# A decoder layer on one core: attention of all batches as one stream of 16 head groups, then everything up to the top-2 choice as one pipeline over eight half batches

**Profiler page.** One profiled execution on the slowest core, in us unless ns is written; L12 is line 12 of the kernel. 1 busy time (PEld: TensorE's weight loads), 2 busy tenths in 40 slices (PEclk: granted clock), 3 DMA queues, 4 the chain that ended last, 5 costly groups with the idle time before them and its releaser, 6 DMA issues.

```text
span 1723.3 us, 27042 instructions
## 1 busy us (share of the span) xinstructions
PE 1422.0 (83%) x7580; PEld 970.4 (56%) x7581; DVE 858.6 (50%) x2633; ACT 645.5 (37%) x1327; POOL 247.4 (14%) x296
## 2 busy tenths in 40 slices
PE   4789998757999876799997579998618999999990
PEld 3445555534555554355555345555517888888870
DVE  3576543756565275655527576552563333333325
ACT  2125454212455521155552115554233333333323
POOL 5000000303000030300003030000051222222224
PEclk9669899866899996599998759999658999999995
DMA  4922210292221029222102832213151111111118
GB/s 139 232 50 38 38 40 2 110 177 71 38 38 40 1 110 171 76 38 38 28 14 98 159 99 38 38 40 146 50 171 47 52 50 51 49 50 51 52 37 295
DMA packets 87665, 131.92 MB, mean 77 GB/s; under 512 B 14881, under 2 KB 46753, under 8 KB 87393
## 3 DMA queue, kind: packets, MB, share of 16 engines
q1 hardware_dynamic: 73872, 100.91, 25.2%
q0 software_dynamic: 7936, 24.20, 3.8%
q10 hardware_dynamic: 5744, 5.43, 1.0%
HBM read 70.34 MB, written 40.98 MB: 65 GB/s over the span
## 4 chain that ended last, share of the span: by engine, by line
PE 58%; DVE 21%; issue 6%; DMA 5%; SPq 4%; POOL 2%; ACT 2%; DVEq 1%; ACTq 0%; POOLq 0%
PE ps L952 12%; PE ps L661 9%; PE ps L939 7%; DVE nmax L1142 7%; PE ps L676 7%; PE ps L662 6%; PE ps L640 6%; DMA kas<-scr_k 4%; PE ps L619 3%; DVE own_block L1151 3%; DVE nmax L1139 2%; SPq L503 2%; PE ps L960 2%; PE ps L665 1%; SPq L487 1%
## 5 line engine op out<-in xcount | busy, mean ns | idle before, releaser
L1010 ACT ACTIVATE pT<-ps 128x512 f32<-128x512 f32 (+3 forms) x768 | 365.1, 491 | 521.1 <-PE ps L665 391.5
L640 PE MATMUL ps<-kas,qs 96*128 96x512 f32 (+2 forms) x768 | 272.9, 451 | 91.0 <-DVE nmax L1151 43.6
L661 PE MATMUL ps<-qs,kas 97*128 97x512 f32 (+2 forms) x768 | 325.2, 424 | 0.3
L662 PE MATMUL ps<-qs,kbs 96*128 96x512 f32 (+2 forms) x768 | 278.2, 362 | 0.0
L1142 DVE TENSOR_REDUCE nmax<-ps 128x1 f32<-128x512 f32 (+3 forms) x256 | 227.2, 888 | 35.3 <-PE ps L640 33.0
L640 PEld LDWEIGHTS ps<-kas,qs 96*128 96x128 f32 x768 | 152.7, 236 | 158.4 <-DVE nmax L1151 94.0
L661 PEld LDWEIGHTS ps<-qs,kas 97*128 97x128 f32 x768 | 154.2, 201 | 141.1 <-ACT pT L1010 107.9
L1151 DVE CUSTOM_DVE_ANT_0 own_block<-ps,tri_q,nmax 128x128 f32<-128x128 f32 x448 | 149.5, 350 | 78.2 <-DVE nmax L1142 55.8
L676 PE MATMUL ps<-pT,vaug 128*17 128x512 f32 (+3 forms) x1536 | 160.9, 499 | 0.0
L662 PEld LDWEIGHTS ps<-qs,kbs 96*128 96x128 f32 x768 | 152.9, 199 | 6.4
L432 POOL TENSOR_TENSOR rstd<-ve,nhalf 128x4 f32<-128x4 f32 x16 | 16.3, 1020 | 931.5 <-DVE ve L1189 931.5
(11 more groups left out here) (197 smaller groups left out, 1856.7 us busy)
## 6 DMA issues: line engine op xcount, KB each, us to landing
xb<-xs SPq DMA_DIRECT2D x72, 129.0 KB, 2.1
scr_q<-stg SPq DMA_DIRECT2D x16, 512.0 KB, 3.2
scr_k<-stg SPq DMA_DIRECT2D x16, 512.0 KB, 3.3
qs<-rs SPq DMA_DIRECT2D x32, 256.0 KB, 7.5
kas<-rs SPq DMA_DIRECT2D x32, 256.0 KB, 7.2
qs<-scr_q SPq DMA_DIRECT2D x64, 128.0 KB, 5.1
kas<-scr_k SPq DMA_DIRECT2D x64, 128.0 KB, 5.9
kbs<-scr_k SPq DMA_DIRECT2D x64, 128.0 KB, 3.6
```

The lines of the kernel that those rows point to most:

```text
L640: ins = pe.matmul(ps[:, slot + bank, 0:n_k], qs[0:KROWS, g % 2, h, i * P:(i + 1) * P], kas[0:KROWS, g % 2, h, k0:k0 + n_k], start=True, st ...
L661: pe.matmul(o, kas[:, g % 2, h, j * P:(j + 1) * P], qs[:, g % 2, h, w0:q1], start=True, stop=False)
L662: ins = pe.matmul(o, kbs[:, h, j * P:(j + 1) * P], qs[0:KROWS, g % 2, h, w0:q1], start=False, stop=not diag)
L1010: act.activation(pT[:, u % 3, h, 0:q1 - q0], ps[:, s2_bank(n), q0 - w0:q1 - w0], ACT.Exp, scale=ATT_SCALE).then_inc(s_exp, 1)
```

**Timings so far.**

- three timed executions: 1716.98, 1729.35, 1732.63 us (median 1729.35)
- span of the profiled execution: 1723.3 us (its own time is not recorded apart from the three above)
- busy, share of the span: TensorE 1422.0 us (83%), VectorE 858.6 (50%), ScalarE 645.5 (37%), GpSimd 247.4 (14%)
- granted TensorE clock, in tenths, 40 slices: 9669899866899996599998759999658999999995
- TensorE busy, in tenths, 40 slices: 4789998757999876799997579998618999999990

**Computes.**

```python
c_kv = x @ W_kv_down                                   # 256 -> 128
k_rope = rotary(c_kv @ W_k_rope); q_rope = rotary(x @ W_q_rope)
k, v, q = c_kv @ W_k_up, c_kv @ W_v_up, x @ W_q        # 16 heads of 16
scores = (q k^T + q_rope k_rope^T) / sqrt(48), causal
x1 = layernorm(x + softmax(scores) v @ W_o)
s = (x1 @ q_w^T + q_b)(ctx @ k_w^T + k_b)^T / 16, masked to -1e9
x2 = layernorm(x1 + softmax(s)(ctx @ v_w^T + v_b))
probs = softmax(x2 @ Wr^T); the top 2 of 8, weights divided by their sum
y = sum of the two experts: (silu(x2 w1_e) * (x2 w3_e)) @ w2_e * weight
out = layernorm(x2 + y)
```

**Modification.** Attention runs as one stream of 16 groups (4 batches x 4). The next batch's projections, in units of half a batch, are dealt between the score units of its first three groups, beside the maxima of group G+1; the first four maxima units of group G+2 come at the end of group G. The outputs of the heads are saved to DRAM unnormalised, with their denominators. The causal mask is no longer a matmul: GpSimd's affine_select writes zeros into the probabilities of the diagonal block, and one VectorE instruction masks and reduces a whole row of scores for the maxima. The two spare score banks at the end of a group are gone, probabilities have four buffers instead of three, and the value products come in pairs of steps. Output projection to top-2 runs after the stream, over eight half batches, each engine with its own order of stages; heads' outputs are loaded already turned, denominators spread over the head's rows, the residual is added by a matmul with the identity, and the norms move to ScalarE, normalising, low parts and mask factors to GpSimd. Expert weights are loaded during this pipeline. The experts and the last pass are as before.

```diff
+PROJ_IN = (("x0", "c0", "q0", "k0"), ("r0", "v0", "x1", "c1"), ("q1", "k1", "r1", "v1"), ())
+COST = {"x": 2.6, "q": 2.6, "k": 2.6, "c": 1.6, "r": 2.6, "v": 1.6, "t": 0.8}
+AHEAD = 4
+BEGIN, END = 1, 37
+AHEAD_AT = 43
+def side_of(G):
+    b, g = divmod(G, NG)
+    main = []
+    if G + 1 < NGB:
+        units = [("s", G + 1, n) for n in range(AHEAD, N_S1)]
+        extra = [(name[0], b + 1, int(name[1])) for name in PROJ_IN[g]] if b + 1 < B else []
+        gap = len(units) // (len(extra) + 1)
+        for m, unit in enumerate(units):
+            main.append(unit)
+            if m % gap == gap - 1 and m // gap < len(extra):
+                main.append(extra[m // gap])
+        main.append(("t", G + 1, 0))
+    costs = [unit_cost(it[2]) if it[0] == "s" else COST[it[0]] for it in main]
+    placed, so_far = [], 0.0
+    for it, cost in zip(main, costs):
+        placed.append((BEGIN + int((END - BEGIN) * so_far / sum(costs)), it))
+        so_far += cost
+    if G + 2 < NGB:
+        placed += [(AHEAD_AT + n, ("s", G + 2, n)) for n in range(AHEAD)]
+    return placed
...
+            def zero(G, u):        # GpSimd
+                for h in range(0, HG, 2):
+                    pool.wait_ge(s_exp, U * HG + h + 2)
+                    pool.affine_select(pT[:, U % DEEP_P, h:h + 2, 0:P], pT[:, U % DEEP_P, h:h + 2, 0:P],
+                                       pattern=[[0, 2], [1, P]], compare_op=ALU.is_ge, fill=zero_later, base=0,
+                                       channel_multiplier=-1).then_inc(s_sel, 1)
...
-                    if diag:
-                        ins = pe.matmul(o[:, q0 - w0:q0 - w0 + P], idb, mask_k, start=False, stop=True)
...
+                for G in range(NGB):   # TensorE
+                    pe.wait_ge(s_mx, (G + 1) * 16)
+                    klow_here(G, 0)
+                    for u in range(N_PV):
+                        U = G * N_PV + u
+                        if u == 8:
+                            klow_here(G, 1)
+                        for h in range(HG):
+                            s2_unit(G, u, h)
+                            for k, _ in SIDE[G]:
+                                if k == u * HG + h:
+                                    side(m)
+                                    m += 1
+                        if u % 2 == 0 and U >= 2:
+                            pv_step(U - 2)
+                            pv_step(U - 1)
...
+                for H in range(NH2 + 1):   # TensorE, after the stream
+                    if H < NH2:
+                        xscores(H)
+                    if H + 1 < NH2:
+                        attn_out(H + 1)
+                    if H < NH2:
+                        turn_probs(H)
+                    if H >= 1:
+                        logits(H - 1)
+                    if H < NH2:
+                        xvalues(H)
+                    if H + 1 < NH2:
+                        turn_x1(H + 1)
+                    if H >= 2 and H % 2 == 0:
+                        counts(H // 2 - 1)
...
-                            dve.tensor_reduce(nmax[:, k:k + 1], both[:, 0:i * P], AX.X, ALU.max).then_inc(s_rest, 1)
...
-                            ins = dve.tensor_tensor_reduce(own_block[:, s1_at(g, n) % 2, m, :], both[:, at_:at_ + P], tri_q[:, :], 1.0,
-                                                           col if i > 0 else CAUSAL, ALU.add, ALU.max, col)
+                        ins = dve.tensor_tensor_reduce(own_scores, own_scores, tri_w[:, T - n_k:T], 1.0, CAUSAL, ALU.add, ALU.max, col)
...
+                for H in range(2):         # GpSimd, after the stream
+                    normalise(H)
+                    att_low(H)
+                    mask_factors(H)
+                    if H == 0:
+                        power(0, 0)
+                for H in range(NH2 + 1):
+                    if H >= 1:
+                        power(1, H - 1)
+                    if H + 1 < NH2:
+                        power(0, H + 1)
+                    if H + 2 < NH2:
+                        normalise(H + 2)
+                        att_low(H + 2)
+                        mask_factors(H + 2)
+                    if H >= 3:
+                        scatter((H - 3) // 2, (H - 3) % 2)
+                scatter(B - 1, 0)
+                scatter(B - 1, 1)
...
+                def invert(H):             # VectorE
+                    dve.reciprocal(den[:, H % 2, :, :], den[:, H % 2, :, :]).then_inc(s_rec, 1)
```

More of the change, by code:

```diff
@@ L31 @@
 NH, HD, DR, DC = 16, 16, 32, 128
-NS, NSP = 77, 96
+NS = 77
 E = 8
@@ L40 @@
 W_ROW = D + 2
+HB = NT // 2
+NH2 = 2 * B
 KROWS = 2 * (HD + DR)
@@ L52 @@
 W_COLS = 1984
[L55 to L61, removed]
+NGB = B * NG
 S1_UNITS = ([(i, (h, h + 1)) for i in range(NT // 2) for h in range(0, HG, 2)]
@@ L160, in layer @@
[L160 to L169, removed]
+        assert top[0] <= lasting + 32768
@@ L452, in batch, with scatter @@
+                def scatter(b, hf):
+                    if hf == 0:
+                        pool.wait_ge(s_meta, b * 2 + 2)
+                        pool.wait_ge(s_x2b, b + 1)
+                        pool.wait_ge(s_slot, b * 2 + 2)
+                        hold(b)
+                    for t in range(hf * HB, (hf + 1) * HB):
                         for k, rows in enumerate((x2, x2b)):
                             pool.indirect_dma_start(
-                                out=xs[:, :], out_offset=bass.IndirectOffsetOnAxis(slots[:, k, t:t + 1], 0),
@@ new lines, in _ @@
+                load_x(1, 0)
+                for h in range(2):
+                    save_parts("q", 0, h)
+                    save_parts("k", 0, h)
+                for h in range(2):
+                    load_heads(0, h)
+                load_heads(1, 0)
+                load_klow(0, 0)
+                load_heads(1, 1)
+                load_klow(0, 1)
+                place_maxima(0)
+                for G in range(NGB):
+                    scores_period(G)
+                save_heads_out(NGB - 1)
@@ new lines, in load_w13 @@
+                def load_w13(n):
+                    w = (w1, w3)[n % 2]
+                    sp.dma_start(w13l[:, n // 2, n % 2, :, :].bitcast(F32), w[n // 2].rearrange("(c p) f -> p c f", p=P)
+                                 ).then_inc(s_wst[n], 16)
+                for H in range(NH2):
+                    load_out(H)
+                    if H >= 2:
+                        for n in range((H - 2) * 3, min((H - 1) * 3, 2 * E)):
+                            load_w13(n)
+                sp.wait_ge(s_t9, NH2)
@@ L615, in _, with products @@
             def _(pe):
-                def products(outp, terms, last=True, first=True):
+                def products(outp, terms, first=True):
                     for n, (a, w) in enumerate(terms):
-                        ins = pe.matmul(outp, a, w, start=first and n == 0, stop=last and n == len(terms) - 1)
+                        ins = pe.matmul(outp, a, w, start=first and n == 0, stop=n == len(terms) - 1)
                     return ins
@@ new lines, in _, with turn @@
+                pv_step(NGB * N_PV - 2)
+                pv_step(NGB * N_PV - 1)
+                turns = [0]
+                def turn(src, ready, H):
+                    pe.wait_ge(ready, (H + 1) * HB)
+                    if turns[0] > 0:
+                        pe.wait_ge(s_turned, turns[0])
+                    turns[0] += 1
+                    for c in range(2):
+                        for t in range(HB):
+                            ins = pe.transpose(ps[:, 2 + c, t * P:(t + 1) * P], src(t)[:, c * P:(c + 1) * P], idf[:, :])
+                    ins.then_inc(s_turn, 1)
@@ new lines, in attn_out @@
+                def attn_out(H):
+                    p = H % 2
+                    if H >= 1:
+                        pe.wait_ge(s_n1, H * HB)
+                    pe.wait_ge(s_xr[p], (H // 2 + 1) * 16)
+                    pe.wait_ge(s_attl, H + 1)
+                    for t in range(HB):
+                        o = ps[:, t // 2, t % 2 * D:(t % 2 + 1) * D]
+                        pe.matmul(o, idf[:, :], xr[:, p, t, :], start=True, stop=False)
+                        tok = slice(t * P, (t + 1) * P)
+                        terms = []
+                        for c in range(2):
+                            vh, vl = wsl(W_O + c * D, D)
+                            terms += [(atth[:, c, tok], vh), (attl[:, c, tok], vh), (atth[:, c, tok], vl)]
+                        products(o, terms, first=False).then_inc(s_o, 1)
@@ new lines, in turn_x1, with xscores @@
+                def turn_x1(H):
+                    turn(lambda t: x1[:, H % 2, t, :], s_n1, H)
+                def xscores(H):
+                    pe.wait_ge(s_turned, turns[0])
+                    if H >= 1:
+                        pe.wait_ge(s_t5r, H)
+                    if H >= 2:
+                        pe.wait_ge(s_t9r, H - 1)
+                    for t in range(HB):
+                        for c in range(2):
```

(132 more changed lines are left out.)

1370 lines of the change are left out of this document (621 added, 749 removed).

**After the run.** Change in run time: +0.83%.

The changed kernel takes 1739.9 us (median of nine executions, 1730.4 to 1750.4) and the kernel before 1723.9 us (nine, 1717.0 to 1732.6): a ratio of 1.0083, 95% interval 1.0052 to 1.0114, so slower by 0.8%. The forecast was 1570 us.

What follows compares the result with a forecast made beforehand. The prediction took TensorE in each batch's attention, and chains of short dependent steps between attentions, as the bound. Stream end at 877, plus 260 for the half-batch pipeline and 433 for experts and last norm, gave 1570 us, range 1515 to 1640.

Steps and rivals of the forecast that it cites:

- the maxima of three more groups: In the attention stream: three more groups of maxima replace the gaps, about 15 us each, 45 in all.
- The gaps go: Between the batches' attentions: the change removes three gaps of 130 us.
- A group costs 45 us without projections, and 31 without maxima too: Attention stream: 12 groups of about 49 us, three of 45 and a last one of 31, about 755.
- The mask matmuls cost 45 us: Score units of the stream: moving the mask matmuls to GpSimd saves some 3 us a group, 45 in all.
- The projections cost 20 us a batch, the length of their matmuls: Inside the attention stream: projections add about 20 us of matmuls a batch, 60 in all.
- 15 us for late loads: At group starts in the stream: 15 us added for loads and rows of maxima that arrive late.
- 260 us for the pipeline: 35 to fill it, eight half batches of 25, 35 to empty it: After the stream: half batches limited by TensorE, GpSimd and their handovers, with filling and emptying, about 260 us.
- The low clock in the half batches: Pipeline after the stream: half batches run with nothing beside them and TensorE at its low clock, about 25 us each.
- The way to the other side: Pipeline: half batches take 45 us if GpSimd's long operations, whole-tile reciprocals and handovers add up; then about 1735 us.

**Why the prediction was wrong.**

The forecast was 1570 us with a range of 1515 to 1640, faster with a chance of 0.93; measured were 1739.9 us, 0.8% slower than before. **The main cause: the next batch's projections, dealt between the attention's matmuls, cost 146 us where the sum had 60 (without them the kernel took 1593.8 us). With loads of rotary rows that came late (45 us against 15) they make the stream of attention 102 us longer than forecast (116 too much in these two terms, some 14 saved in the others, such as the maxima of three more groups); the pipeline over half batches behind it is 67 us longer. The two use up the whole gain of 154 us that was forecast from removing 390 us of gaps.** Changes of order or place that leave the plan as it is (denominators inverted in a compact tile, the first two half batches loaded before the stream ends, normalising on VectorE instead of GpSimd, maxima units later where rotary rows are being loaded, VectorE's low parts before the maxima) bring the kernel to 1593.7 us, about 0.92 of the kernel before.

- *The gaps go.* Right: three times 130 us between the batches' attentions are gone, and the scores of a batch follow those of the one before.
- *A group costs 45 us without projections, and 31 without maxima too.* Right for the first, not for the second: the last batch's groups took 46.0, 43.5, 41.5 and 38.9 us, 170 together against 166. The maxima add some 5 us to a group and not 14, because a group without them rests on ScalarE instead: TensorE waited 4.0 us for the exponentials of the last one, which took 32.9 us before.
- *The mask matmuls cost 45 us.* Right in the stream: with them put back it became 45 us longer, and the kernel took 1770.8 us, 31 more. GpSimd's select takes 0.43 us, and TensorE waited 0.3 us for it in the whole stream.
- *The projections cost 20 us a batch, the length of their matmuls.* **This step failed first.** Without the projections of batches 1 to 3 the kernel took 1593.8 us, 146 less: 49 a batch. Their own matmuls did take the forecast 20 (20.6 in the profile). Some 15 more are the scores, maxima and values, which run slower beside them, at a lower granted clock, and some 12 are rests of TensorE. One source of the rests is shown: the projections and the maxima share two pairs of banks, and a pair came free only after the maxima of the next unit (1.10 us) and the low part (1.09 us). Taking the low part first gave 1700.6 us, 39 less. With one of 3 or 6 product terms kept, which leaves out 43 us of matmuls, it was 1712.6, only 27 less: part of what matmuls give up comes back as clock and rests. How the 15 divide into clock and handovers is not shown.
- *15 us for late loads.* Mis-sized: without the rotary rows' loads after batch 0 the kernel took 1694.5 us, 45 less. These loads take 6 to 8 us on the chain, and the first units that need them stood right behind their issue. With those units put later and every load kept, it took 1703.9 us, 36 less.
- *260 us for the pipeline: 35 to fill it, eight half batches of 25, 35 to empty it.* These terms add up to 270, not 260, and it took 327: 46 to fill it (972.2 to 1018.6, where the first cross-attention scores start), seven steps of 30 on average, and 71 for the last half batch and the emptying. The first two steps took 24, close to the forecast 25, and the last three 34 to 38. The term that was left out is VectorE's reciprocal of 128x1024: it took 6.55 us, and each half batch waited for it; a plain copy in its place gave 1696.9 us, 43 less. Loading and normalising two half batches during the last group gave 1710.2 us, 30 less. The two together, with normalising on VectorE, gave 1666.5, and the pipeline then took 257. Why the late half batches are longer was not tried; from 1100 to 1300 us GpSimd's scatters are 21% of the chain, some 43 us.
- *The low clock in the half batches.* Right as a level: a mean of 0.59 to 0.64 of full speed, so mostly at 1.2 GHz of 1.2 and 2.4. Raising it by extra matmuls does not pay: the clock went to 0.83, and the kernel took 1689.6 us against 1679.2 for the same version without them (one with compact reciprocals and early first half batches).
- *The way to the other side* was named: half batches of 45 us, because reciprocals and handovers add up, 1735 us. The time came out near that by luck: this rival had the stream as forecast and 165 us more in the pipeline, and the runs showed 102 more in the stream and 67 in the pipeline. The mechanism came in part, and nothing of the kind had been asked of the stream, which lost more.

In the profiled execution the parts are: the stream starts 7 us earlier than forecast (99.9 against 107) and takes 872 us instead of 770, so it ends 95 late, at 972; the pipeline adds 67, and the experts and the last pass keep their 433. That makes 1732 from 1570.

The Trainium skill, page "VectorE: DVE Perf Modes", section "First, the fixed hardware budget", says that VectorE's reciprocal is an iterative divide with a repeat count of 8. The trace agrees in that it is far dearer than a simple operation: 6.55 us for 1024 elements a row are 6.4 ns each, and a copy takes 0.68 ns each, a multiplication of two tiles 1.18; the repeats themselves are not seen in it. The forecast's sum held no price for it.

**What to carry to other kernels.**

Work that is dealt into a full stream is not priced by its matmuls alone (here 20 us a batch of 49): price also the buffers that it holds, from its first write until the last reader in the reader's own order, and let the reader that frees a shared buffer go before work that only follows (39 us here). Do the same for a load whose room comes free late: ask how many units stand between its issue and its first use. A value that is the same over many rows is inverted before it is spread, not after (6.55 us for the spread tile of a half batch, 0.9 us for the compact one of a batch).

**What was not expected of the hardware.**

- Reciprocal of 128x1024 float32 on VectorE: 6.55 us; copy of the same tile 0.69 us.
- Less matmul work lowered the clock: with three quarters of the projections' products left out (68 of 90 a batch) and all else kept, the mean granted clock from 118 to 770 us fell from 0.89 to 0.86, and 43 us less of matmuls gave 27 us. With the projections gone whole, and the rests that they cause with them, it was 0.94.
- Multiplying two tiles of 128x1024 took GpSimd 2.34 us and VectorE 1.21 us.
- Eight matmuls ahead of each of five waits in a half batch raised the granted clock of a pipeline of short steps from 0.64 to 0.83, and the kernel took 10 us more.
